# Two attention layers on one core: the order of the items within a turn, rewritten

## The diff under test

In both layers km moves from behind S7 to ahead of T0, QX moves ahead of D, and K0 moves from behind Q to ahead of A. In layer 0, W0 moves from behind PV5 to behind N1, W1 from behind S15 to behind T9, W2 from behind D to behind PV7, and N1 keeps its place behind S5. No instruction is added or taken away.

```diff
 ORDER = (
-    ("qh S0 S1 K1 qm S2 V0 S3 kh V1 S4 V2 N0 T0 T1 S5 N1 T2 T3 S6 PV0 PV1 S7 km T4 T5 S8 PV2 PV3 N2 T6 T7 S9 PV4 PV5 W0 "
-     "S10 T8 T9 S11 PV6 PV7 N3 S12 T10 T11 S13 PV8 PV9 S14 PV10 PV11 E S15 W1 X0 X1 D W2 QX A G Q K0 OUT"),
-    ("qh S0 S1 K1 qm S2 V0 S3 kh V1 S4 V2 N0 T0 T1 S5 T2 T3 S6 PV0 PV1 S7 km T4 T5 S8 PV2 PV3 T6 T7 S9 PV4 PV5 "
-     "S10 T8 T9 S11 PV6 PV7 S12 T10 T11 S13 PV8 PV9 S14 PV10 PV11 E S15 D QX A G Q K0 OUT"),
+    ("qh S0 S1 K1 qm S2 V0 S3 kh V1 S4 V2 N0 km T0 T1 S5 N1 W0 T2 T3 S6 PV0 PV1 S7 T4 T5 S8 PV2 PV3 N2 T6 T7 S9 PV4 PV5 "
+     "S10 T8 T9 W1 S11 PV6 PV7 W2 N3 S12 T10 T11 S13 PV8 PV9 S14 PV10 PV11 E S15 X0 X1 QX D K0 A G Q OUT"),
+    ("qh S0 S1 K1 qm S2 V0 S3 kh V1 S4 V2 N0 km T0 T1 S5 T2 T3 S6 PV0 PV1 S7 T4 T5 S8 PV2 PV3 T6 T7 S9 PV4 PV5 "
+     "S10 T8 T9 S11 PV6 PV7 S12 T10 T11 S13 PV8 PV9 S14 PV10 PV11 E S15 QX D K0 A G Q OUT"),
 )
```

## The program it belongs to

```
x = x + tanh(g_xattn[0]) * attention_0(layernorm(x), ctx, mask0)     # context layer-normed inside
x = x + tanh(g_ffn[0])   * int8_ffn(layernorm(x))
x = x + tanh(g_xattn[1]) * attention_1(layernorm(x), ctx, mask1)
x = x + tanh(g_ffn[1])   * fp4_ffn(layernorm(x))     # weights in blocks of 16, grid 0, .5, 1, 1.5, 2, 3, 4, 6
```

## Where the time went without the edit

| What | us |
|---|---|
| median of three runs | 662.85 |
| the profiled execution, its time | 663.47 |
| the profiled execution, its span | 661.7 |
| busy: TensorE matmuls / VectorE / ScalarE / GpSimd | 488.0 / 392.5 / 249.7 / 133.5 |
| a turn of layer 0, from one projection to the next (148.72 to 170.69) | 21.97 |
| TensorE / VectorE / ScalarE / GpSimd busy in that turn | 19.56 / 16.39 / 12.60 / 11.34 |
| a turn of layer 1, likewise (455.76 to 478.57) | 22.81 |
| TensorE / VectorE / ScalarE / GpSimd busy in that turn | 20.77 / 12.93 / 11.27 / 4.25 |

### One profiled run, no edit

One profiled execution on the slowest core, in us unless ns is written; L12 is line 12 of the kernel. 1 busy time (PEld: TensorE's weight loads), 2 busy tenths in 40 slices (PEclk: granted clock), 3 DMA queues, 4 the chain that ended last, 5 costly groups with the idle time before them and its releaser, 6 DMA issues.

```text
span 661.7 us, 10430 instructions
## 1 busy us (share of the span) xinstructions
PE 488.0 (74%) x3886; PEld 336.2 (51%) x3886; DVE 392.5 (59%) x1184; ACT 249.7 (38%) x521; POOL 133.5 (20%) x148
## 2 busy tenths in 40 slices
PE   3118365898898878645756779998999888678885
PEld 3015233566566645434355456676666456356553
DVE  3361152686678555596894634655464543689983
ACT  3003021665465533234552243544554245122220
POOL 1022020345544540000002211121112000021220
PEclk9999575999999976776986778989998797679997
DMA  5333985554663380040001636536533500000000
GB/s 178 133 106 72 272 272 107 121 129 103 144 132 96 77 192 2 18 94 1 0 1 44 161 60 152 119 89 140 119 88 71 115 1 2 1 8 9 14 15 14
DMA packets 42823, 57.42 MB, mean 87 GB/s; under 512 B 19046, under 2 KB 35238, under 8 KB 40960
## 3 DMA queue, kind: packets, MB, share of 16 engines
q1 hardware_dynamic: 42772, 56.75, 35.5%
HBM read 43.60 MB, written 12.95 MB: 85 GB/s over the span
## 4 chain that ended last, share of the span: by engine, by line
PE 36%; DVE 26%; issue 24%; DMA 7%; ACT 4%; POOL 1%; SPq 1%; POOLq 0%; ACTq 0%; DVEq 0%
PE psum L1236 8%; DMA arena<-in_ctx_n 5%; DVE arena L903 4%; PE psum L1269 3%; PE psum L1451 3%; PE psum L1220 3%; PE psum L1253 3%; PE psum L1287 3%; PE psum L1333 2%; DVE arena L907 2%; PE psum L1468 2%; PE psum L1300 2%; DVE arena L894 2%; DMA arena<-k_scr 1%; DVE arena L889 1%
## 5 line engine op out<-in xcount | busy, mean ns | idle before, releaser
L1269 PE MATMUL psum<-arena 99*112 99x375 bf16 (+1 forms) x256 | 90.1, 368 | 41.2 <-issue 24.6
L659 ACT ACTIVATE arena<-psum 125x448 f32<-125x448 f32 x192 | 94.5, 542 | 64.2 <-PE psum L1287 62.5
L907 DVE CUSTOM_DVE_ANT_0 arena<-psum,maskqk 112x375 bf16<-112x375 f32 x128 | 68.4, 545 | 49.2 <-issue 48.5
L903 DVE TENSOR_REDUCE arena<-psum 112x1 f32<-112x375 f32 x128 | 65.9, 541 | 50.4 <-PE psum L1269 49.2
L490 POOL TENSOR_TENSOR arena<-arena 128x224 f32<-128x224 f32 (+1 forms) x32 | 33.8, 1058 | 264.9 <-ACT arena L644 264.9
L1287 PEld LDWEIGHTS psum<-arena 102*125 102x125 bf16 x768 | 71.2, 148 | 17.1 <-ACT arena L659 5.5
L1287 PE MATMUL psum<-arena 102*125 102x112 bf16 x768 | 74.3, 232 | 3.3 <-ACT arena L659 3.3
L1269 PEld LDWEIGHTS psum<-arena 99*112 99x112 bf16 (+1 forms) x256 | 34.3, 138 | 71.8 <-issue 53.0
L877 DVE SCALAR_TENSOR_TENSOR arena<-psum,b_k,arena 128x375 f32<-128x375 f32 x32 | 19.5, 609 | 71.1 <-PE psum L1236 71.1
L1236 PE MATMUL psum<-arena,w_k 128*128 128x375 f32 x128 | 58.8, 591 | 1.8 <-DVE arena L877 1.8
L1300 PE MATMUL psum<-arena 125*32 125x112 f32 x1536 | 59.0, 274 | 0.0
(11 more groups left out here) (206 smaller groups left out, 737.9 us busy)
## 6 DMA issues: line engine op xcount, KB each, us to landing
k_scr<-arena SPq DMA_DIRECT2D x48, 187.5 KB, 2.8
arena<-k_scr SPq DMA_DIRECT2D x16, 562.5 KB, 6.2
arena<-k_scr SPq DMA_DIRECT2D x16, 375.0 KB, 7.7
arena<-in_ctx_n SPq DMA_DIRECT2D x2, 1500.0 KB
arena<-in_ctx_n SPq DMA_DIRECT2D x8, 375.0 KB
arena<-k_scr SPq DMA_DIRECT2D x16, 187.5 KB, 8.8
arena<-in_ctx_T SPq DMA_DIRECT2D x8, 375.0 KB, 3.4
q_scr<-arena SPq DMA_DIRECT2D x48, 56.0 KB, 2.2
```

The lines of the kernel that those rows point to most:

```text
L659: act.activation(pr[k % NP], t_bank[k % 2][0:KP, 0:GROUP * SQ], ACT.Exp).then_inc(s["p_ready"], 1)
L903: dve.tensor_reduce(nmax[:, k:k + 1], s_bank[at_bank][0:SQ, 0:SK], AX.X, ALU.max, negate=True).then_inc(s["nmax_ready"], 1)
L907: dve.tensor_tensor_reduce(masked[at_bank], s_bank[at_bank][0:SQ, 0:SK], maskqk[:, :], 1.0, -2 * INF, ALU.add, ALU.max, accum_out=nmax[:, ...
L1269: pe.matmul(s_bank[at % NS][0:SQ, 0:SK], qx[i][0:rows, k, :], kx[i][0:rows, k, :], start=True, stop=True).then_inc(s["s_mm"], 1)
```

## Forecast, written ahead of the run

A turn of either layer was taken as bound by TensorE, busy about nine tenths of it. Layer 1's 5 us and layer 0's 3 us made 8 us gained: 655 us, 8 times in 10 between 645 and 670.

## Measured

New time over old: 1.034, so slower.

The changed kernel took 684.88 us (median of four, 682.60 to 689.96), the kernel before 662.89 us beside it (662.29 to 665.13): a ratio of 1.034, 95% interval 1.027 to 1.040. It is 22 us slower. The profiled execution of the changed kernel took 689.96 us, with a span of 688.2 us, and it was the slowest of the four.

What follows compares the result with a forecast made beforehand.

Steps and rivals of the forecast that it cites:

- The price of the later exponentials: Middle of a turn: four exponentials wait for the keys' 0.82 us second rounding, until about 161.2; TensorE loses 1.0 to 1.2 us.
- the wait ahead of the scores: Tail: TensorE's 1.30 us (layer 0) or 0.73 us (layer 1) before next scores, covered by keys' rows landing 1.6 us sooner.
- The weight passes and the maxima's split: Layer 0: GpSimd's passes hold VectorE in the split, eating about half the gain; 0.5 us a turn left, 3 us over six.
- the whole hold: Layer 0: split operations each held for a GpSimd pass, two of about 1.5 us; 18 us lost, 670 us; slower 0.36.
- The gain in layer 1: Layer 1 turns: 1.0 + 0.75 - 1.0 = 0.75 us gained a turn, 5 us over seven turns.
- the one for the division: Tail: TensorE's 0.40 us wait for VectorE's division, filled by K0 ahead of A and G; about 1 us a turn gained.

## Review

### Why the prediction was wrong

The prediction was 655 us, 8 us faster, with a range of 645 to 670 us; the kernel took 684.9 us. The main cause of the measured outcome is TensorE's clock in layer 0. The change makes TensorE wait anew for the exponentials and for the split of the row maxima, and behind such a spell the granted clock fell from 1.00 to 0.50. Five turns of layer 0 went from 109.2 us at a mean clock of 0.99 to 136.0 us at 0.79; they grew by 26.7 us, the whole span by 26.5 us, and TensorE was busy 22.0 us longer in them with the same work.

- **The price of the later exponentials.** The prediction said that TensorE loses 1.0 to 1.2 us of a turn because four exponentials wait for the keys' second rounding. The exponentials came when it said, 2.3 us after GpSimd's subtraction began, and the wait was close to that: 1.40 us in place of 0.29. The step that failed is the price: a wait was counted at its own length, and a fall of the clock behind it at nothing. With the rounding alone moved in the kernel before, it took 678.9 us beside 661.5, and turns with one and the same wait took 22.62 us at a clock of 1.00 and 27.4 us at 0.75. With useless matmuls put into that wait, and nothing else changed, the clock stayed at 1.00, the first four turns took 22.62 us each, and the kernel was back at 663.4 us beside 664.2 us for the kernel before. So the place of the rounding costs 0.1 to 0.7 us a turn, and the clock behind the idle spell up to 4.8 us more. What it was to buy came: in these turns the wait ahead of the scores, 0.69 to 1.30 us before, was gone.
- **The weight passes and the maxima's split.** Ahead of their transpose the row maxima are split into bf16 parts by small casts and subtractions on VectorE. The prediction saw that VectorE is held while GpSimd works, took 0.5 us a turn off its sum for it, and put the whole hold (3 us a turn, 670 us) on the slower side. This term was too small. With the weight steps alone moved forward the whole hold is what happened: two casts of 16 numbers a row took 1.80 and 1.50 us in place of 0.17, TensorE waited 3.63 us in place of 0.33, and the kernel took 687.2 us beside 661.5. But there too more than the wait was paid: useless matmuls in it brought the kernel to 670.6 us (beside 664.2) with the casts held as before. Of the 5.1 us that a turn was longer, 2.8 us were the clock and 2.4 us the wait. The Trainium skill's page "SBUF — State Buffer", section "Who interferes with whom", says that VectorE's casts and tensor-scalar operations in a two-port mode and GpSimd exclude each other for a whole instruction, while reductions never contend. The trace agrees: the cast from 151.09 to 152.89 us ended with the pass from 151.07 to 152.86, and all 128 row maxima of that run's layer 0 took 0.53 to 0.55 us. In which mode the casts ran, no run here shows.
- **The two together.** In the changed kernel's later turns of layer 0 the split's hold hardly shows as a wait of TensorE. At half clock TensorE was busy 13.56 of 13.60 us and reached the split late anyway. One cost hides behind the other, so their prices can't be added: over five turns of layer 0 they cost 16.2 and 22.1 us alone and 26.7 us together, with the new tail order. With the rounding put back in layer 0 and the rest of the change kept, the kernel took 672.0 us beside 661.5.
- **The gain in layer 1.** Predicted were 0.75 us a turn, 5 us in all, as the balance of waits. The size came out: the layer went from 153.8 to 148.9 us, and over all the profiles it took 148.8 to 150.4 us in three kernels with its new order and 153.8 to 155.8 us in five with its old one. The reason holds in part. The waits that were to go went: the one for the division, which K0 now fills, and the one ahead of the scores. This counts without any help of the clock: with the rounding alone moved in layer 0, where layer 1 keeps its old order, its first four turns all ran at 1.00 and took 92.8 us, with 0.64 to 1.75 us of wait ahead of the scores in each, and the changed kernel's four took 89.4 us at 1.00. But the old wait varies: 13 turns at 1.00 in the five profiles with the old order took 21.89 to 23.82 us, 22.6 on the mean, and the 12 in the three with the new one 22.35 to 22.37 us, so 0.3 us a turn was gained and not 0.75. TensorE waits 1.0 us for the exponentials, and a new wait of 0.73 us stands ahead of the projection, because K0 no longer covers Q's evacuation. The other part of the gain was the clock, for which the prediction had no term: 7 of the old order's 20 turns ran at 0.93 (23.57 and 24.25 us are those of the kernel before), and none of the new order's 12. Why it holds better in this order was not tried, and one profile a kernel makes the shares rough.

The Trainium skill's page "TensorE: Matmul & The Clock Gate", section "A second HAM failure mode: psum-queue depth-cycling", describes a kernel in which short idle spells between groups of matmuls make the clock swing between its two levels. The trace here agrees, with 13.6 us at 0.50 in a turn whose longest wait was 1.40 us. The prediction had no term for it.

What stays open: the new tail order was not run by itself in layer 0, so its own worth there isn't known; no run filled both waits of the changed kernel; and of its five layer 0 turns the profile tells which wait came before each fall, but not by itself which of the two would have sufficed in each.

### What to carry to other kernels

In a kernel that TensorE bounds at a full clock, an order of work that makes it wait at a new place can cost more than the length of the wait: look at the granted clock of the turns behind it. A cheap test is useless matmuls in the wait: if the kernel becomes faster with more work and the granted clock of those turns rises, it was the clock. Before long GpSimd passes are moved, look which small VectorE casts they will meet, above all on the path that releases TensorE.

### What was not expected of the hardware

Useless work made the kernel faster: four matmuls a turn in six turns took it from 678.9 to 663.4 us, seven a turn in five turns from 687.2 to 670.6 us. The length of a wait did not settle what followed it: with the rounding alone moved, one and the same wait of 1.85 us was followed once by no fall, twice by about 3.4 us at 0.50 and once by 13.5 us; layer 1 with a wait of 1.01 us a turn stayed at 1.00 in the four turns looked at, and in the kernel before its first turn fell to 0.50 for 3.3 us with no wait over 0.50 us in it. And a cast of 112 x 16 numbers, 0.17 us when GpSimd rests, took 1.80 us beside one of its passes.
